# A graph layer on one core: first layer in whole batches, bases and totals by products, other load order, identity products

**Profile.** One profiled execution on the slowest core, in us unless ns is written; L12 is line 12 of the kernel. 1 busy time (PEld: TensorE's weight loads), 2 busy tenths in 40 slices (PEclk: granted clock), 3 DMA queues, 4 the chain that ended last, 5 costly groups with the idle time before them and its releaser, 6 DMA issues.

```text
span 501.1 us, 13385 instructions
## 1 busy us (share of the span) xinstructions
PE 454.2 (91%) x4713; PEld 383.4 (77%) x4713; DVE 381.8 (76%) x1289; ACT 298.8 (60%) x443; POOL 338.6 (68%) x336
## 2 busy tenths in 40 slices
PE   1617999999999999999999999999999999999753
PEld 0405888888888888888888888878878788878453
DVE  6604578888889887888788888778778678697665
ACT  4107666667676776667666666666666657555402
POOL 0477777777777777777777777777777777772000
PEclk9965899999999999999999999999999999999955
DMA  5366443343432434232323333233223322000000
GB/s 159 89 107 186 116 118 103 88 125 85 111 105 74 116 88 102 72 104 74 95 66 108 71 66 102 65 82 82 65 53 98 49 52 50 9 7 5 2 2 17
DMA packets 29694, 39.68 MB, mean 79 GB/s; under 512 B 8428, under 2 KB 15095, under 8 KB 29614
## 3 DMA queue, kind: packets, MB, share of 16 engines
q1 hardware_dynamic: 17632, 34.79, 24.1%
q0 software_dynamic: 10400, 2.68, 6.5%
q10 hardware_dynamic: 1582, 1.18, 0.9%
HBM read 37.93 MB, written 0.70 MB: 77 GB/s over the span
## 4 chain that ended last, share of the span: by engine, by line
PE 70%; DVE 13%; issue 6%; DMA 4%; SPq 2%; DVEq 2%; ACT 1%
PE picked L556 27%; PE sums L577 24%; PE hps L537 10%; PE zps L598 6%; DVE acc L852 5%; DVE mx L801 3%; DMA pix<-pick_table 3%; SPq L317 2%; DVE prod L828 1%; PE hps L694 1%; PE picked L694 1%; DVEq L844 1%; DVE hot L788 1%; DMA prod<-pick_src 1%; DMA pick_table<-src_hl 1%
## 5 line engine op out<-in xcount | busy, mean ns | idle before, releaser
L389 POOL DMA_INDIRECT mx<-x_table,src_sb x325 | 337.4, 1038 | 115.0 <-issue 98.1
L556 PE MATMUL picked<-pick_hi,hot 128*128 128x208 f16 x918 | 186.5, 257 | 14.5 <-DVE mx L801 10.7
L577 PE MATMUL sums<-prod,hid 128*65 128x80 f32 (+8 forms) x1568 | 191.1, 261 | 0.1
L556 PE MATMUL picked<-pick_lo,hot 128*128 128x208 f16 x918 | 185.6, 256 | 0.0
L801 DVE TENSOR_REDUCE mx<-picked 128x32 f32<-128x416 f32 (+1 forms) x241 | 135.8, 564 | 39.1 <-PE picked L556 38.3
L577 PEld LDWEIGHTS sums<-prod,hid 128*65 128x65 f32 x1568 | 160.2, 139 | 2.6 <-issue 0.9
L437 ACT ACTIVATE s_sb<-sums 65x480 f32<-65x480 f32 (+5 forms) x206 | 107.9, 533 | 89.3 <-PE sums L577 86.7
L852 DVE TENSOR_TENSOR acc<-z_sb,acc 128x4 f32 (+8 forms) x784 | 110.5, 166 | 28.8 <-DVE acc L852 15.3
L556 PEld LDWEIGHTS picked<-pick_hi,hot 128*128 128x128 f16 x918 | 91.1, 99 | 49.3 <-issue 33.7
L828 DVE TENSOR_TENSOR prod<-mx,within 128x512 f32<-128x512 f32 (+8 forms) x98 | 106.0, 1081 | 20.5 <-DMA mx<-x_table,src_sb 13.2
L556 PEld LDWEIGHTS picked<-pick_lo,hot 128*128 128x128 f16 x918 | 91.1, 99 | 2.5 <-issue 0.6
(11 more groups left out here) (89 smaller groups left out, 80.8 us busy)
## 6 DMA issues: line engine op xcount, KB each, us to landing
pix<-pick_table SPq DMA_DIRECT2D x20, 320.0 KB
pix<-pick_table SPq DMA_DIRECT2D x21, 288.0 KB
pix<-pick_table SPq DMA_DIRECT2D x20, 287.5 KB
pix<-pick_table SPq DMA_DIRECT2D x21, 258.8 KB
mx<-x_table,src_sb POOLq DMA_INDIRECT x325
ea<-edge_t SPq DMA_DIRECT2D x48, 66.0 KB
pix<-pick_table SPq DMA_DIRECT2D x6, 256.0 KB
pix<-pick_table SPq DMA_DIRECT2D x6, 230.0 KB
```

The source lines that it names most:

```text
L389: pool.indirect_dma_start(out=mx[:, n % MXB * TB + t, :], out_offset=None, in_=x_table, in_offset=bass.IndirectOffsetOnAxis(ap=src_sb[:, a ...
L556: last = nc.tensor.matmul(to, hot[n % HOTB][:, c, at:at + P], part[:, c, :, :], start=(c == 0 and part is pick_hi), stop=(c == 1 and part ...
L577: last = nc.tensor.matmul(sums[g % SUMB][0:HX, (t - first) * cols:(t - first + 1) * cols], hid[:, n % HB * TB + t, :], product(n)[:, t, :, ...
```

**Old kernel.**

| | before |
| --- | --- |
| time, median of 3 | 505.31 us (502.49 to 505.33) |
| profiled execution | 502.94 us, span 501.1 us |
| TensorE busy (PE), weight loads (PEld) | 454.2 us (91%), 383.4 us |
| VectorE (DVE) | 381.8 us (76%) |
| ScalarE (ACT) | 298.8 us (60%) |
| GpSimd (POOL) | 338.6 us (68%) |
| granted TensorE clock, 30 to 50 us | 0.50 |
| the same, 60 to 470 us | 1.00 |
| the same, 480 to 501 us | 0.50 |
| TensorE busy, 30 to 40 us, 40 to 50 us | 2.40 us, 6.51 us of 10 |
| TensorE busy, 50 to 120 us | 70.0 us of 70 |
| row numbers of the gathers ready (L760 ends) | 14.84 us |

**Task.**

```python
N_NODES, N_EDGES, C, ED, HIDDEN = 3125, 100000, 16, 8, 64      # dst is sorted
xn = max(layernorm(x), 0)                                      # x: [3125, 16]
h = silu(edge_attr @ W1 + b1)                                  # first layer, [100000, 64]
We = (h @ W2 + b2).reshape(-1, 16, 16)                         # one 16 x 16 matrix per edge
msg = einsum('ei,eio->eo', xn[src], We)
aggr = segment_sum(msg, dst, 3125) / max(count(dst), 1)[:, None]
out = layernorm(aggr + xn @ root + bias) * ln_w + ln_b
return x + silu(out + xn)
```

**Modification.**

- First layer: one group of eight products into both banks of `hps` and one activation of 16 tiles per batch, in slot 0, instead of two groups and two activations of 8 tiles in slots 0 and 2.
- Bases: the registers' first nodes are copied by ScalarE from the `base` product, and the rounds' totals from another small product; their two tables in memory are gone. The table of `mores` stays, stored and loaded later, and is waited for only where it is read.
- Order of transfers: the node table is stored by the sync queue, ahead of the loads of `pix`; the loads of batch 1 wait for the row numbers, those of batch 2 for the relative positions; the destinations come in one load, later.
- Gathers: 317, and eight tiles more are selected on chip.
- Idle TensorE runs identity products: 6 early, 11 after the last messages, 11 shortly before the last folds.
- Folds: those of one batch move from the last batch's slots into the two before.

```diff
-PICKS_OF = {3: (11, 10), 4: (10, 10), 5: (10, 10), 6: (10, 9), 7: (10, 9), 8: (9, 9), 9: (9, 9), 10: (9, 8), 11: (8, 8)}
+PICKS_OF = {3: (11, 11), 4: (10, 10), 5: (10, 10), 6: (10, 10), 7: (10, 9), 8: (9, 9), 9: (9, 9), 10: (9, 9), 11: (8, 8)}
...
+EARLY = 6
+LAST = 11
...
+            sp.wait_ge(s_xh, 1)
+            table = x_table.rearrange("(l h) c -> l h c", h=HIGHS)
+            sp.dma_start(table[0:LOW0, :, :], xh[0:LOW0, 0:HIGHS, :]).then_inc(s_table, 16)
+            sp.dma_start(table[LOW0:LOW, :, :], xh[:, HIGHS:WINS, :]).then_inc(s_table, 16)
             sp.wait_ge(s_hilod, 32)
             load_picks(0)
-            sp.wait_ge(s_spanw, 3)
-            sp.dma_start(node_table.rearrange("(r k) -> r k", k=HALF), span_node[:, :]).then_inc(s_spand, 16)
-            sp.dma_start(more_table.rearrange("(r k) -> r k", k=HALF), span_more[:, :]).then_inc(s_spand, 16)
-            sp.dma_start(total_table.rearrange("(r k) -> r k", k=1), span_total[:, :]).then_inc(s_spand, 16)
+            sp.wait_ge(s_row, 1)
             load_picks(1)
             load_features(1)
-            sp.wait_ge(s_spand, 48)
-            sp.dma_start(nodes[:, :], node_table.rearrange("(a k) -> a k", a=1)).then_inc(s_span, 16)
-            sp.dma_start(mores[:, :], more_table.rearrange("(a k) -> a k", a=1)).then_inc(s_span, 16)
-            sp.dma_start(totals[:, :], total_table.rearrange("(a k) -> a k", a=1)).then_inc(s_span, 16)
+            sp.wait_ge(s_rel, 2)
             load_picks(2)
             for c in range(2, EAB):
                 load_features(c)
+            sp.dma_start(more_table.rearrange("(r k) -> r k", k=HALF), span_more[:, :]).then_inc(s_spand, 16)
+            load_picks(PIXB)
+            sp.wait_ge(s_spand, 16)
+            sp.dma_start(mores[:, :], more_table.rearrange("(a k) -> a k", a=1)).then_inc(s_span, 16)
...
-                nc.scalar.activation(hid[:, at:at + HALF, 0:HID].rearrange("p (q t) k -> p q t k", q=2),
-                                     hps[:, :, 0:QUAD * HID].rearrange("p q (t k) -> p q t k", k=HID), ACT.Silu).then_inc(s_h, 1)
+                at = n % HB * TB
+                nc.scalar.activation(hid[:, at:at + TB, 0:HID], hps[:, :, :].rearrange("p q (t k) -> p (q t) k", k=HID),
+                                     ACT.Silu).then_inc(s_h, 1)
...
+            hidden(0)
+            act.dma_start(dst_sb[:, :], dst_edge).then_inc(s_dst, 16)
...
+            for k, part in enumerate((slice(0, FIRST), slice(FIRST, NT))):
+                act.wait_ge(s_rel, k + 1)
+                nc.scalar.activation(nodes[:, part], base[k][0:1, :], ACT.Copy).then_inc(s_nodes, 1)
...
+                    if n == 0 and j == 2:
+                        act.wait_ge(s_total, 1)
+                        nc.scalar.activation(totals[:, :], zps[0:1, 0:NH], ACT.Copy).then_inc(s_totals, 1)
...
+            def keep_warm(bank, times):
+
+                for _ in range(times):
+                    nc.tensor.matmul(bank[:, 0:P], ident[:, :], ident[:, :], start=True, stop=True)
+
+            def hidden(n):
+                per = CHUNK * HALF // TB
+                c = n // per
+                if n % per == 0:
                     pe.wait_ge(s_ea[c % EAB], 32 * (c // EAB + 1))
+                if n >= 1:
+
+                    pe.wait_ge(s_h, n)
+                for a in range(TB // HALF):
+                    for q in range(2):
+                        of = slice(q * ROWS, q * ROWS + EX)
+                        last = nc.tensor.matmul(hps[:, q, a * QUAD * HID:(a + 1) * QUAD * HID],
+                                                ea[c % EAB][of, n % per * TB // HALF + a, :], w1_diag[of, :],
+                                                start=True, stop=True)
                 last.then_inc(s_hps, 1)
...
+            keep_warm(sums[0], EARLY)
...
+                    if n == 0 and j == 1:
+                        pe.wait_ge(s_rootc, 1)
+                        pe.wait_ge(s_spanw, 3)
+                        nc.tensor.matmul(zps[0:1, 0:NH], span_total[:, :], ident[0:NH, 0:NH], start=True, stop=True).then_inc(s_total, 1)
...
             messages(NR - 1)
+            keep_warm(sums[0], LAST)
+            pe.wait_ge(s_fold, NT - 12)
+            keep_warm(sums[0], LAST)
...
+                first = (n - 3) * TB
+                tiles = range(first, first + TB)
+                if n == NB - 3:
+                    tiles = range(first, first + TB + HALF)
+                if n == NB - 2:
+                    tiles = range(first + HALF, first + 2 * TB)
+                return [(f // TB, f % TB) for f in tiles]
```

More of the change, by code:

```diff
@@ L109, in gnn_layer @@
 def gnn_layer(nc, x, edge_t, dst_edge, src_edge, pick_src, dst_rows, w1_rows, w2_rows, root_rows, close_rows, rows,
-              floor_rows, marks, x_table, pick_table, node_table, more_table, total_table, out):
+              floor_rows, marks, x_table, pick_table, more_table, out):
     fp32, i32, fp16 = mybir.dt.float32, mybir.dt.int32, mybir.dt.float16
@@ L157, in gnn_layer @@
         span_more = sb("span_more", [NH, HALF], i32)
-        span_total = sb("span_total", [NH, 1], i32)
+        span_total = sb("span_total", [NH, 1])
         nodes = sb("nodes", [1, NT], i32)
@@ L236, in gnn_layer @@
         s_diag = sem("s_diag")
+        s_nodes = sem("s_nodes")
+        s_total = sem("s_total")
+        s_totals = sem("s_totals")
         s_rootd = sem("s_rootd")
@@ L313, in load_features @@
                 if c >= EAB:
-                    sp.wait_ge(s_hps, (c - EAB + 1) * CHUNK)
+                    sp.wait_ge(s_hps, (c - EAB + 1) * CHUNK * HALF // TB)
                 of = slice(c * CHUNK, min((c + 1) * CHUNK, NH))
@@ L353, in _ @@
                 load_features(c)
+            sp.dma_start(more_table.rearrange("(r k) -> r k", k=HALF), span_more[:, :]).then_inc(s_spand, 16)
+            load_picks(PIXB)
+            sp.wait_ge(s_spand, 16)
+            sp.dma_start(mores[:, :], more_table.rearrange("(a k) -> a k", a=1)).then_inc(s_span, 16)
             for n in range(PIXB, NB):
-                load_picks(n)
+                if n > PIXB:
+                    load_picks(n)
                 if (n - PIXB) % (CHUNK * HALF // TB) == CHUNK * HALF // TB - 1:
@@ L362, in _ @@
             sp.wait_ge(s_table, 32)
-            sp.wait_ge(s_span, 48)
+            sp.wait_ge(s_span, 16)
             for i, part in enumerate(PARTS):
@@ L403, in _ @@
             act.dma_start(floor[:, :, :], floor_rows).then_inc(s_mark, 16)
-            act.dma_start(dst_sb[:, 0:FIRST], dst_edge[:, 0:FIRST]).then_inc(s_dst, 16)
             act.wait_ge(s_one, 2)
@@ L409, in _ @@
             nc.scalar.activation(stat[:, 1, :], stat[:, 0, :], ACT.Sqrt, scale=1.0 / C, bias=eps[:, :]).then_inc(s_sd, 1)
[L410 to L413, removed]
             act.wait_ge(s_warm, 1)
             nc.scalar.activation(warm[:, 0:1], one[:, :], ACT.Silu).then_inc(s_warm, 1)
-            def hidden(n, a):
-                act.wait_ge(s_hps, 2 * n + a + 1)
-                if n >= HB and a == 0:
+            def hidden(n):
+                act.wait_ge(s_hps, n + 1)
+                if n >= HB:
                     act.wait_ge(s_sum, SUM_AT[n - HB + 1])
                     act.wait_ge(s_further, (n - HB) // PER_ROUND + 1)
-                at = n % HB * TB + a * HALF
-                nc.scalar.activation(hid[:, at:at + HALF, 0:HID].rearrange("p (q t) k -> p q t k", q=2),
-                                     hps[:, :, 0:QUAD * HID].rearrange("p q (t k) -> p q t k", k=HID), ACT.Silu).then_inc(s_h, 1)
+                at = n % HB * TB
+                nc.scalar.activation(hid[:, at:at + TB, 0:HID], hps[:, :, :].rearrange("p q (t k) -> p (q t) k", k=HID),
+                                     ACT.Silu).then_inc(s_h, 1)
             def evacuate(n, i):
@@ L466, in hots @@
                                      scale=-1.0 / SCALE).then_inc(s_hots1, 1)
-            hidden(0, 0)
+            hidden(0)
+            act.dma_start(dst_sb[:, :], dst_edge).then_inc(s_dst, 16)
             act.wait_ge(s_xT, CH)
@@ L473, in _ @@
             nc.scalar.activation(xT[0:rest, full, :], pT[0:rest, full * P:(full + 1) * P], ACT.Copy).then_inc(s_xTc, 1)
-            hidden(0, 1)
             act.dma_start(root_diag[:, :], root_rows).then_inc(s_rootd, 16)
-            act.dma_start(dst_sb[:, FIRST:NT], dst_edge[:, FIRST:NT]).then_inc(s_late, 16)
             act.wait_ge(s_small, 2)
-            hidden(1, 0)
+            hidden(1)
+            for k, part in enumerate((slice(0, FIRST), slice(FIRST, NT))):
+                act.wait_ge(s_rel, k + 1)
+                nc.scalar.activation(nodes[:, part], base[k][0:1, :], ACT.Copy).then_inc(s_nodes, 1)
             distances(1)
             hots(1)
-            hidden(1, 1)
             act.dma_start(w2_cols[:, :, :], w2_rows).then_inc(s_w2, 16)
@@ L497, in _ @@
                         if j == 0:
-                            hidden(n + 2, 0)
-                        if j == 2:
-                            hidden(n + 2, 1)
```

(51 more changed lines are left out.)

**Outcome.** New time over old: 0.9734, so faster.

| | before | changed |
| --- | --- | --- |
| time, median | 504.12 us (502.49 to 505.33, 4 runs) | 490.48 us (489.29 to 492.12, 4 runs) |
| profiled execution, span | 502.94 us, 501.1 us | 492.12 us, 490.3 us |
| sums of the third batch begin | 63.8 us | 55.5 us |
| sums of the 37th batch begin | 346.5 us | 333.5 us |
| the last gather's instruction ends | 454.48 us | 448.66 us |

The ratio of the times is 0.9734 (95% interval 0.9686 to 0.9781): 2.7% faster, 13.4 us of 504.12. The profiled execution is the slowest of the four of the changed kernel and shows 10.8 us of that.

What follows compares the result with a forecast made beforehand. It took TensorE and GpSimd's gathers as joint bounds, the gathers deciding how much of TensorE's gain arrives: 505.3 less 16 (TensorE held by gathers), 5 (identity products) and 2 (folds) gives 482 us, range 472 to 492 us.

Steps and rivals of the forecast that it cites:

- The fill: Before TensorE's steady work: without the bases' memory round trip and 6.74 us blocked issue, it starts 10 to 15 us earlier.
- The first layer: On TensorE, one group per batch drops one pair of seams, about 0.3 us, 49 times: 10 to 15 us.
- The eight more selected tiles: On TensorE, 32 more products at 0.82 us per eight cost 3.3 us.
- The gathers: On GpSimd, eight fewer at 1.34 us save 10.7 us and a start 3.5 us earlier: 14 us.
- How far the gathers hold TensorE: In steady work, TensorE alone would gain about 22 us; gathers hold it to some 16 us.
- The tail: At the end, identity products holding the clock give about 5 us, folds moved forward 1 to 2 us more.
- the folds moved forward: In the tail, sixteen folds moved forward may give 1 to 2 us.
- The identity products: In the tail, if they hold the clock, half of the closing products' 5.70 and 5.56 us goes, about 5 us.
- The strongest way to a slower kernel: Earlier loads delay batch 0 and gathers, longer activations the evacuations, idle products the closing: about 511 us; slower chance 0.03.

**Why the prediction was right, and where its sizes were off.**

The prediction said 482 us with a range from 472 to 492 us; the kernel took 490.48 us. The direction and the frame were right: TensorE and GpSimd's gathers run side by side, both had to get shorter, and the gathers keep back part of TensorE's gain. But of the 23 us forecast some 14 came. Five terms of its sum were off, all of them too large, and the time lies only 1.5 us inside the range: that the range held was in part luck.

**The main cause of the 13.4 us.** TensorE's steady work starts 8.3 us earlier (the third batch's sums begin at 55.5 us, before at 63.8 us) and runs shorter batches (8.18 us in place of 8.31 us), so that the 37th batch is 13.0 us ahead; the gathers, eight fewer, then fall behind TensorE, and of the lead a net 2.3 us goes, so that the last batch's sums begin 10.7 us earlier. Each part is needed: with the tables in memory and the load order of before put back the kernel lost 5.9 us, with two first-layer groups per batch 4.3 us, with 325 gathers 7.9 us, each uncertain by about 3 us. These costs are not shares of one sum, since whichever of the two streams is later sets the end.

**The fill: 10 to 15 us expected, 8.3 us measured.** The fill is the time until TensorE works steadily, here told by the third batch's sums. The prediction took out of it the way of the bases through memory and the blocked issue behind it, and that mechanism was right: with these tables and their load order put back, two loads of edge features were held in the queue for 8.25 us behind the small stores, ScalarE got to the selection indices of the second batch at 39.96 us in place of 28.26 us, and the third batch's sums began at 67.0 us. Whether the stores, the wait for their return or the order of the loads did it was not tried apart.

In the kernel before the gathered rows of the first batch were late as well:

```profile
36.48 0.56 DVE L828 TENSOR_TENSOR prod<-mx,within 128x384 f32<-128x384 f32 x1 [13.17 <-DMA mx<-x_table,src_sb]
```

In the changed kernel this first product begins at 26.28 us without such a wait. With the tables put back it begins at 26.43 us, so that gain alone did not bring the third batch forward.

What the prediction did not have is a new wait of the change itself. The rounds' totals now go through ScalarE. Their product on TensorE was done at 33.38 us, but ScalarE copied them only at 42.02 us, behind the zeroing of an accumulator (2.82 us), an activation, and the work on two batches of indices. TensorE stood still for 5.73 us, to 43.33 us, since it needs them in its registers, and from 40.4 to 50.6 us the granted clock was 0.50. VectorE's wait of 4.39 us for the fourth batch's indices, to 40.65 us, ran beside it; ScalarE waited only 0.41 us for them. An earlier copy of the totals was not tried; up to 40.25 us TensorE's next group would also have waited for that activation of ScalarE.

**The first layer: 10 to 15 us expected, about 8 us of TensorE's time measured.** A seam is the idle time of the weight loader where a group of products meets its neighbours. The prediction took 0.3 us for one pair of seams, 49 times. With two groups put back a batch took 8.34 us in place of 8.18 us, so 49 batches are worth about 8 us on TensorE, and 4.3 us of it reached the end. The rows give much the same: before, a group of four took 0.63 us from its first load to the next selection's, so two take 1.26 us, and one group of eight takes 1.06 us. The eight more selected tiles, priced at 3.3 us, were not measured alone; the kernel with two groups, which has them too, takes 0.03 us a batch more than the kernel before, which gives an estimate of 1.4 us.

**The gathers: 14 us earlier expected, 5.8 us measured.** They started at 15.22 us, 3.2 us earlier, close to the expectation. Eight fewer were priced at a flat 1.34 us. But the mean instruction went from 1038 to 1063 ns, which over 317 gathers takes back 7.9 us of the 10.7 us. A gather that begins while one of VectorE's products runs waits for the product's end and ends 0.82 us after it; 77 of the 317 gathers began so and lost 32.9 us, against 27.2 us in 76 of them before. With the products cut in two, the gathers lost 15.3 us in all in place of 37.8 us and ended 22.5 us earlier. So the price of a gather was no constant. Why the catches got dearer in the changed kernel was not tried; the seven dearest ones, as the gather of 2.14 us at 407.66 us, began about 0.2 us into a product and so waited for nearly all of it.

The Trainium skill, "SBUF — State Buffer", section "Who interferes with whom", says that an instruction of VectorE with two inputs in SBUF contends with one of GpSimd that reads SBUF, and that issue order decides which of them waits. The trace agrees as to the gathers: of the gathers, which read their row numbers from SBUF, those that start inside a product are held, and the 75 that start ahead of one have a mean of 0.95 us. It shows no product that waited: the nine products of 1280 columns that began during a gather took 1.49 us, as did the three that did not. The same section infers that such an instruction leaves the making of descriptors alone; here these gathers were held as a whole, and the measurement decides, though the trace does not tell which part of a gather waits.

**How far the gathers hold TensorE.** The prediction gave TensorE alone a gain of 22 us, of which the gathers would let 16 us through; 10.7 us came through at the last batch. That follows from the terms above: TensorE was ahead by 13.0 us at the 37th batch, not by 22 us. From there to the last batch it took 122.0 us, and 118.4 us with the products cut in two, where no product waits for gathered rows; so the gathers held the last twelve batches for about 3.6 us. The chain of waits of the changed kernel has GpSimd on 67% and issue on 21%, which reads as if the gathers set the pace throughout. They did not: with the stream 22.5 us shorter the time stayed the same within its interval, 0.9731 against 0.9734 of the kernel before, as TensorE has little idle time right beside it. A gain under about 3 us cannot be seen there, and VectorE had 7.1 us more work: up to the 37th a batch took 8.23 us in place of 8.18 us, which takes about half of the 3.6 us back.

**The tail: 7 us expected.** In the profiled executions next to nothing came: from the start of the last batch's sums to the end it took 34.8 us, 34.9 us before. No gain of the folds moved forward shows, for which the prediction had 1 to 2 us: from those sums to the addition of the accumulators it took 15.0 us, 14.0 us before, and 60 folds still came behind the start of those sums, 64 before. The 48 last ones run one after another from 462 us. The identity products were worth 3.4 us over all runs (0.9801 without them, uncertain by about 3 us), where the prediction had 5 us: they put off the last fall of the clock, to 473.9 us in the profiled execution, in the middle of the closing products, against 468.0 us, ahead of them all, without them. The Trainium skill, "TensorE: Matmul & The Clock Gate", Part 1, says that the clock follows how busy TensorE has lately been; the trace agrees as far as that among the changed kernel and its variants only the one whose TensorE was idle for 7.29 us ahead of the closing products saw it fall before them.

The strongest way to a slower kernel did not come about: it had batch 0 and the gathers delayed by the earlier loads, the copies of the sums held up by longer activations, and the closing delayed by idle products. But the gathers of batch 0 had been issued by 21.7 us, TensorE's waits for ScalarE's copies of the sums were 1.1 us as before, and the closing products followed VectorE's addition within 0.24 us.

**What to carry to other kernels.**

Where two engines both run nearly without idle time, price each stream by itself and take the later end; undoing a part on either side then costs a good share of its size (here 4.3 of 8 us on TensorE, 7.9 of the 8.5 us by which 325 gathers end later), and the parts do not add up. A chain of waits names the stream that is later by a hair: before spending work on it, read how far the next one lies behind, for instance from the waits between them, stage by stage. And a price per instruction that was read from a busy stretch contains collisions, which change when anything moves; look at the spread of the durations, not at their mean alone. A table in memory that gives way to a product and a copy moves the wait to the engine that copies: look where the copy stands in that engine's order.

**What was not expected of the hardware.**

A gather's instruction takes 0.944 us on GpSimd with 0.305 us between two, and up to 2.24 us when one of VectorE's products began just before it. Cutting each product in two cost VectorE 7.1 us (105.9 to 113.0 us) and gave GpSimd 22.6 us (337.1 to 314.5 us), since a held gather is let in after the part in which it began (35 of 37 ended 0.82 us after that part's end).

The granted clock at the end differed between executions of similar kernels, from a last fall 1.7 us after the first closing product had begun to one 5.1 us after it, over six executions with the same identity products. The closing products took 11.25 us without them, and 7.9 to 10.2 us with them.
